# Feed-forward of eight tiles instead of four kept in SBUF and computed among and behind the last experts, the last stage's steps laid out one by one

**Profiler page.** How to read it: one execution, slowest core, us unless ns; L and a number is a source line. 1 busy time by engine, 2 the same in 40 slices (tenths; PEclk the granted TensorE clock), 3 DMA queues, 4 the chain that set the end, 5 groups by cost and what they waited for, 6 DMA issues and landing times.

```text
span 572.2 us, 16500 instructions
## 1 busy us (share of the span) xinstructions
PE 520.3 (91%) x5456; PEld 400.2 (70%) x5456; DVE 384.5 (67%) x1463; ACT 310.3 (54%) x1012; POOL 322.5 (56%) x390
## 2 busy tenths in 40 slices
PE   3899899999999999999999999999999999999600
PEld 1657787778887777888777788887876666767400
DVE  2036877797797979778797978876768253344253
ACT  1244658575584857558485755858356321423123
POOL 3466807676776857677685867764132241345334
PEclk9599999999999999999999999999999999999955
DMA  9905620211111101011010101006100225896583
GB/s 248 236 18 147 133 85 14 89 43 58 44 53 50 42 20 41 27 40 26 28 41 9 41 20 39 24 12 195 34 12 10 82 54 150 215 224 119 88 276 115
DMA packets 61603, 45.84 MB, mean 80 GB/s; under 512 B 16630, under 2 KB 60162, under 8 KB 61568
## 3 DMA queue, kind: packets, MB, share of 16 engines
q1 hardware_dynamic: 54608, 40.20, 24.5%
q0 software_dynamic: 5376, 4.36, 4.3%
q10 hardware_dynamic: 1584, 0.84, 0.5%
HBM read 29.08 MB, written 19.83 MB: 85 GB/s over the span
## 4 chain that ended last, share of the span: by engine, by line
PE 85%; POOL 4%; DVE 3%; DMA 3%; issue 2%; ACT 1%; ACTq 1%; SPq 1%; POOLq 0%; DVEq 0%
PE bank L610 13%; PE bank L738 11%; PE bank L767 9%; PE bank L756 5%; PE bank L721 5%; PE bank L715 5%; PE bank L615 5%; PE bank L799 3%; PE bank L821 3%; PE bank L810 3%; PE bank L835 3%; PE bank L656 3%; PE bank L645 3%; PE bank L681 3%; PE bank L848 2%; PE bank L620 2%
## 5 line engine op out<-in xcount | busy, mean ns | idle before, releaser
L1318 ACT ACTIVATE prob_b<-score_b,negmax_b 128x128 f32<-128x128 f32 x256 | 99.3, 397 | 72.2 <-DVE negmax_b L1753 72.2
L2161 POOL DMA_INDIRECT slots_dram<-row,slot_no x64 | 65.2, 1019 | 71.0 <-DVE slot_no L1828 54.5
L2101 POOL TENSOR_TENSOR qk_rs<-qk_ms,minus_half 128x16 f32<-128x16 f32 x32 | 94.8, 2964 | 2.7
L1753 DVE CUSTOM_DVE_ANT_0 score_b<-bank,mask_b 128x128 f32<-128x128 f32 x256 | 56.5, 286 | 29.7 <-PE bank L738 29.3
L767 PE MATMUL bank<-wvo,att_bT 128*128 128x256 f32 x256 | 59.6, 384 | 0.2 <-ACT att_bT L1331 0.2
L767 PEld LDWEIGHTS bank<-wvo,att_bT 128*128 128x128 f32 x256 | 47.4, 190 | 9.1 <-ACT att_bT L1331 1.1
L2139 POOL TENSOR_SCALAR_AFFINE_SELECT prob_a<-prob_a 128x512 f32<-128x512 f32 x64 | 45.0, 738 | 13.9 <-ACT prob_a L1280 13.9
L1318 ACT ACTIVATION_READ_ACCUMULATOR prob_b<-score_b,negmax_b 128x1 f32 x256 | 50.1, 196 | 0.0
L1763 DVE TENSOR_TENSOR prob_b<-prob_b,rec_b 128x512 f32<-128x512 f32 x64 | 46.3, 724 | 2.2
L2181 POOL DMA_INDIRECT y_dram<-e_out,ex x16 | 24.8, 1553 | 37.2 <-issue 19.1
L1325 ACT ACTIVATE prob_bT<-bank 128x512 f32<-128x512 f32 x64 | 37.0, 606 | 7.2 <-PE bank L610 5.6
(11 more groups left out here) (172 smaller groups left out, 1204.9 us busy)
## 6 DMA issues: line engine op xcount, KB each, us to landing
ew<-in_ew SPq DMA_DIRECT2D x12, 352.0 KB
slots_dram<-ex SPq DMA_DIRECT2D x16, 136.5 KB
ex<-slots_dram SPq DMA_DIRECT2D x16, 136.5 KB, 3.0
ewd<-in_ewd SPq DMA_DIRECT2D x12, 176.0 KB
xT<-in_xT SPq DMA_DIRECT2D x16, 128.0 KB, 2.1
ctxT<-in_ctxT SPq DMA_DIRECT2D x16, 128.0 KB
x_in<-in_x SPq DMA_DIRECT2D x16, 128.0 KB
y_dram<-row SPq DMA_DIRECT2D x16, 128.0 KB, 1.8
```

What stands on the lines that cost most here:

```text
L1318: ins = eng.activation(prob_b[:, h, :], score_b[:, h, :], ACT.Exp, bias=negmax_b[:, h:h + 1], scale=-1.0, accum_out=den_b[:, h:h + 1])
L1753: ins = eng.tensor_tensor_reduce(score_b[:, h, :], bk_sb[g][:, P * j:P * j + P], mask_b[:, :], -SCALE_B, 3.0e38, ALU.add, ALU.min, negmax_ ...
L2101: eng.tensor_tensor(out, eps_tile, minus_half[:, 0:n], ALU.pow).then_inc(done_s, 1)
L2161: eng.indirect_dma_start(out=slots_dram[:, :], out_offset=bass.IndirectOffsetOnAxis(ap=slot_no[:, k:k + 1], axis=0), in_=row[:, :], in_off ...
```

**Starting point.**

- time, median of 3 runs (lowest to highest): 575.39 us (574.78 to 577.44)
- profiled execution, its own time: 573.95 us
- its span in the trace: 572.2 us
- TensorE matmul busy: 520.3 us (91%)
- VectorE busy: 384.5 us (67%)
- GpSimd busy: 322.5 us (56%)
- ScalarE busy: 310.3 us (54%)
- HBM read, written: 29.08 MB, 19.83 MB

**Task.**

```python
def ffn(x):
    scores = softmax(x @ gate_w.T)
    topk_w, topk_i = top_k(scores, 4); topk_w /= topk_w.sum(-1)
    # each expert takes its first 128 tokens: buf (token numbers), wbuf (weights)
    xg = xpad[buf]
    mid = silu(xg @ w_gate) * (xg @ w_up)
    eout = (mid @ w_down) * wbuf[..., None]
    y = zeros.at[buf].add(eout)
    shared = (silu(x @ sw_gate) * (x @ sw_up)) @ sw_down
    return y + shared
x = layernorm(x + attn(x))
x = layernorm(x + xattn(x, ctx, seg))
return layernorm(x + ffn(x))
```

**Modification.** F_STORED goes from 12 to 8, so the rows of tiles 8 to 15 stay in SBUF and are added there, and y_dram[1] gets four more stores of zeros at the start. One unit's blocks that ran ahead of the experts now run among them, and most of the last unit's run at the end. The loads of the sums no longer wait for the last f_out: each waits for its array's scatters, and those of the second array also for the last f_gate and f_upper, whose input's space they take. The loops of the last stage become single steps (load_sum, finish_shared, finish_stats, finish_root, finish_scale, store_out) that each engine's list orders, the loads and f_ steps between them. The PSUM banks of the f_ and d_ steps are dealt out anew, and the steps ahead of and behind the hardware loop stand in another order on every engine; the loop itself is unchanged. In the cut diff, TensorE's lists are shown from the last router step to the first experts and from d_project(10) to the end.

```diff
-F_STORED = NTOK // P - F_TILES
+F_STORED = NTOK // P - 2 * F_TILES
...
-        bk_fg = [bank[2], bank[6]]
-        bk_fu = [bank[4], bank[7]]
-        bk_fd = [bank[7], bank[1]]
-        bk_dx = [bank[3], bank[5]]
-        bk_dg = [bank[2], bank[4]]
-        bk_dm = [bank[0], bank[0]]
-        bk_do = [bank[7], bank[1]]
+        bk_fg = [bank[5], bank[6]]
+        bk_fu = [bank[7], bank[2]]
+        bk_fd = [bank[3], bank[7]]
+        bk_dx = [bank[6], bank[1]]
+        bk_dg = [bank[0], bank[3]]
+        bk_dm = [bank[2], bank[1]]
+        bk_do = [bank[2], bank[4]]
...
+            tokens = "(g j p) c -> g p j c"
+
+            def load_sum(n, g):
+
+                eng.wait_ge(d_added[n], 16 * E // 2)
+                if n == 1:
+                    eng.wait_ge(f_up_psum, SB * F_UNITS)
+                    eng.wait_ge(f_gate_psum, SB * F_UNITS)
+                yv = y_dram[n][0:NTOK, :].rearrange(tokens, p=P, j=FJ)
+                eng.dma_start(fin_in[n][g].rearrange("p (j c) -> p j c", c=CM), yv[g]).then_inc((y0_in, y1_in)[n][g], 16)
+
+            def store_out(g):
+                eng.wait_ge(e_done, g + 1)
+                ov = y_out.rearrange("b s c -> (b s) c").rearrange(tokens, p=P, j=FJ)
+                eng.dma_start(ov[g], fin_out[g].rearrange("p (j c) -> p j c", c=CM)).then_inc(final_out, 16)
...
-            tokens = "(g j p) c -> g p j c"
-            ov = y_out.rearrange("b s c -> (b s) c").rearrange(tokens, p=P, j=FJ)
-            eng.wait_ge(f_down, TILES)
-            for n, y_in in enumerate((y0_in, y1_in)):
-                eng.wait_ge(d_added[n], 16 * E // 2)
-                yv = y_dram[n][0:NTOK, :].rearrange(tokens, p=P, j=FJ)
-                for g in late_groups + early_groups if n == 0 else range(FG):
-                    eng.dma_start(fin_in[n][g].rearrange("p (j c) -> p j c", c=CM), yv[g]).then_inc(y_in[g], 16)
-            for g in range(FG):
-                eng.wait_ge(e_done, g + 1)
-                eng.dma_start(ov[g], fin_out[g].rearrange("p (j c) -> p j c", c=CM)).then_inc(final_out, 16)
+            load_sum(0, 3)
+            load_sum(0, 4)
+            load_sum(0, 1)
+            load_sum(0, 5)
+            load_sum(0, 2)
+            load_sum(0, 0)
+            load_sum(1, 0)
+            load_sum(1, 5)
+            load_sum(1, 1)
+            load_sum(1, 3)
+            load_sum(1, 2)
+            load_sum(1, 4)
+            store_out(0)
+            load_sum(0, 6)
+            load_sum(0, 7)
+            load_sum(1, 7)
+            store_out(1)
+            load_sum(1, 6)
+            store_out(2)
+            store_out(3)
+            store_out(4)
+            store_out(5)
+            store_out(6)
+            store_out(7)
...
+            c_ranks(15)
+            eng.wait_ge(f_y, 1)
+            f_out(2)
+            eng.wait_ge(f_y, 2)
+            f_out(3)
+            f_gate(4)
+            eng.wait_ge(f_y, 4)
             f_upper(4)
+            eng.wait_ge(f_mid, 4)
             f_gate(5)
             f_upper(5)
-            c_turn(15)
             eng.wait_ge(f_mid, 5)
-            f_upper(6)
-            c_router(15)
+            f_gate(6)
+            eng.wait_ge(f_mid, 6)
+            d_turn(0)
             f_out(4)
+            d_turn(1)
+            d_gate_up(0)
+            d_gate_up(1)
+            d_turn(2)
             f_out(5)
-            eng.wait_ge(f_y, 5)
+            d_turn(3)
...
+            d_project(10)
+            f_gate(8)
+            eng.wait_ge(d_xT, 14)
+            d_turn_mid(11)
+            d_gate_up(13)
+            eng.wait_ge(d_out, 11)
+            d_turn_mid(12)
             d_turn(14)
-            eng.wait_ge(d_mid, 12)
-            d_gate_up(13)
-            eng.wait_ge(d_midT, 11)
-            d_turn_mid(11)
-            d_project(10)
+            d_project(11)
             d_turn(15)
-            d_project(11)
-            d_turn_mid(12)
+            d_project(12)
+            eng.wait_ge(d_mid, 14)
+            f_out(8)
+            eng.wait_ge(d_xT, 16)
+            d_turn_mid(13)
             d_gate_up(14)
-            eng.wait_ge(d_midT, 13)
-            d_turn_mid(13)
-            d_project(12)
+            f_out(9)
+            eng.wait_ge(f_y, 9)
+            d_gate_up(15)
+            eng.wait_ge(d_out, 12)
             d_project(13)
             d_turn_mid(14)
-            d_gate_up(15)
-            eng.wait_ge(d_out, 13)
+            f_gate(9)
+            d_turn_mid(15)
             d_project(14)
+            f_out(10)
+            eng.wait_ge(f_y, 10)
+            f_out(11)
+            eng.wait_ge(d_out, 15)
+            f_upper(9)
+            d_project(15)
+            f_gate(10)
+            eng.wait_ge(f_y, 12)
+            f_upper(10)
+            eng.wait_ge(f_mid, 10)
             f_gate(11)
-            d_turn_mid(15)
             f_upper(11)
-            d_project(15)
             f_out(12)
-            eng.wait_ge(d_out, 16)
             f_out(13)
             eng.wait_ge(f_y, 13)
             f_out(14)
...
+            def finish_scale(g):
+                eng.wait_ge(e_rstd, g + 1)
+                for j in range(FJ):
+                    cols = slice(CM * j, CM * j + CM)
+                    ins = eng.activation(fin_out[g][:, cols], fin_in[0][g][:, cols], ACT.Identity,
+                                         bias=fin_bias[:, g, j:j + 1], scale=fin_rstd[:, g, j:j + 1])
+                ins.then_inc(e_done, 1)
...
+            f_gate_exp(10)
             f_gate_exp(11)
+            finish_scale(0)
             f_result(12)
             f_result(13)
+            finish_scale(1)
+            finish_scale(2)
             f_result(14)
+            finish_scale(3)
             f_result(15)
-
-            for g in range(FG):
-                eng.wait_ge(e_rstd, g + 1)
-                for j in range(FJ):
-                    cols = slice(CM * j, CM * j + CM)
-                    ins = eng.activation(fin_out[g][:, cols], fin_in[0][g][:, cols], ACT.Identity,
-                                         bias=fin_bias[:, g, j:j + 1], scale=fin_rstd[:, g, j:j + 1])
-                ins.then_inc(e_done, 1)
-
+            finish_scale(4)
+            finish_scale(5)
+            finish_scale(6)
+            finish_scale(7)
...
+            def finish_shared(g):
+
+                eng.wait_ge(y0_in[g], 16)
+                eng.wait_ge(f_y, FJ * (g + 1))
+                fin = fin_in[0][g]
+                eng.tensor_tensor(fin, fin, y_shared[g], ALU.add).then_inc(e_sum, 1)
+
+            def finish_stats(g):
+                eng.wait_ge(y0_in[g], 16)
+                eng.wait_ge(y1_in[g], 16)
+                if g in late_groups:
+                    eng.wait_ge(e_sum, late_groups.index(g) + 1)
+                then = link(eng, chain_e_norm, 2 * g)
+                fin = fin_in[0][g]
+                then(eng.tensor_tensor(fin, fin, fin_in[1][g], ALU.add))
+                for j in range(FJ):
+                    ins = eng.bn_stats(fin_stats[:, g, j, :], fin[:, CM * j:CM * j + CM])
+                then(ins)
+                for j in range(FJ):
+                    ins = eng.bn_aggr(fin_mv[:, g, j, :], fin_stats[:, g, j, :])
+                ins.then_inc(e_var, 1)
...
-                for j in range(FJ):
-                    ins = eng.bn_aggr(fin_mv[:, g, j, :], fin_stats[:, g, j, :])
-                ins.then_inc(e_var, 1)
+            finish_shared(4)
+            finish_shared(5)
+            finish_stats(0)
+            finish_stats(1)
+            finish_stats(2)
+            finish_stats(3)
+            finish_stats(4)
+            finish_stats(5)
+            finish_shared(6)
+            finish_shared(7)
+            finish_stats(6)
+            finish_stats(7)
...
+            def finish_root(g):
+
+                eng.wait_ge(e_var, g + 1)
+                then = link(eng, chain_e_rstd, 2 * g)
+                eng.tensor_scalar(fin_neg[:, g, :], fin_mv[:, g, :, 0], -1.0, None, ALU.mult)
+                then(eng.tensor_scalar(fin_var[:, g, :], fin_mv[:, g, :, 1], LN_EPS, None, ALU.add))
+                then(eng.tensor_tensor(fin_rstd[:, g, :], fin_var[:, g, :], minus_half[:, 0:FJ], ALU.pow))
+                eng.tensor_tensor(fin_bias[:, g, :], fin_neg[:, g, :], fin_rstd[:, g, :], ALU.mult).then_inc(e_rstd, 1)
```

More of the change, by code:

```diff
@@ L212, in layer @@
         fin_in = (cut((score_b, prob_b)), cut((x2T_all,)))
-        early_groups, late_groups = list(range(F_STORED // FJ)), list(range(F_STORED // FJ, FG))
+        late_groups = list(range(F_STORED // FJ, FG))
         y_shared = [t[:, :] for t in (qk_cos, qk_sin, qk_rot, qk_sq)] + cut((prob_a,))
@@ L517, in _ @@
                 store_rows(i - 4)
+            load_gate_up(0)
+            load_seg(15)
+            swap_latents(14)
             load_ctx(15)
-            load_gate_up(0)
+            load_x(15)
+            keep_input(12)
+            load_down(0)
+            store_rows(12)
+            load_down(1)
             load_gate_up(1)
-            load_down(0)
```

(321 more changed lines are left out.)

402 lines of the change are left out of this document (171 added, 231 removed).

**Forecast.** TensorE, full in the body, does no work from 545 to 560 us, so the gain lies at the end: 9.5 us earlier issue plus 3 us faster landing, 575.4 - 12.5 = 562.9 us; predicted 563 us, range 555 to 570.

**Effect.** The edit saved 1.5% of the run time.

The kernel after takes 566.88 us (median of 4 runs, 564.61 to 568.60) against 575.09 us beside it: ratio 0.9853, 95% interval 0.9817 to 0.9890. That is 8.2 us or 1.5% less.

What follows compares the result with a forecast made beforehand.

Steps and rivals of the forecast that it cites:

- the issue and the landing of the second array: Loads of the sums: second array issued near 534 us, 9.5 us earlier, first landing in 3 instead of 5.93 us.
- The last two groups: Tail: their feed-forward ends near 545 us, so they join the chain of GpSimd's roots in time.
- that moving four blocks brings the last product 6.9 us sooner: End of the experts: four 1.73 us blocks moved behind d_project(15) bring that product and the last scatters 6.9 us sooner.
- The rival: Among the experts: with less feed-forward left, TensorE waits 1 us for each of 16 experts, giving 579 us; slower chance 0.05.
- the tail behind the first sum: End: stays as before, GpSimd's eight roots running from 551.42 to 565.1 us before, and 7 us following.

Runs made afterwards that it cites:

- two other kernels with the same steps so far: New kernel with four blocks back ahead of the last product (first d_turn 466.62 us; 570.49 us), and with the old wait back (467.57 us; 579.13 us).
- the kernel with few weights: Old kernel with new waits and the last unit's blocks behind the last expert, experts 8 to 15 loading only 8 partitions of each weight array: 567.68 us, ratio 0.9863.

**Why the prediction was right, and where its steps were not.**

The forecast was 563 us, within 555 to 570, and faster; the kernel took 566.9 us, 8.2 us less than before. The range held it, but one step was incomplete and one term too small.

**The main cause.** The second array's rows are loaded from 535.0 us instead of 543.5 us, and the first sum of the last stage starts at 537.8 instead of 549.6 us. Three parts of the change bear on it. The first two were each taken away by themselves; the third was not taken away cleanly:
- The loads no longer wait for the last f_out. With that wait put back into the new kernel, it took 579.1 us.
- Four feed-forward blocks run behind the last expert's product. With these back ahead of it, 570.5 us.
- The third unit's feed-forward runs among the experts, so that they start at 464.8 instead of 479.6 us (466.6 and 467.6 in two other kernels with the same steps so far). With that unit ahead of the experts again, 578.4 us, and TensorE idle 6.2 of 50 us in their stage; but in that variant the load queue also stood still for 21 us, so its loss is not the unit's alone.

The new waits alone in the old kernel gave a ratio of 0.994, the new waits with the blocks behind 0.998, the whole change 0.985. The new order of the start, the middle and the banks wins nothing without the new wait (579.1 us); whether the rest would win as much without that order was not run. That the third unit can lie among the experts goes with the eight tiles kept in SBUF: experts' scatters into the second array start only when the rows stored there have landed, so those rows must be ready early, and kept rows need not be. That is read from the program; no run puts the third unit there with four tiles kept.

**Right: the issue and the landing of the second array.** The forecast had them issued near 534 us, by the end of the last gate and up product, and landing in 3 us. They were issued at 535.0 us, and the first sum started 2.8 us later. The limit was the other of the two waits, that for the last scatter: issued at 528.8 us, it landed 6.2 us later, beside the first array's loads. The last two groups joined the chain of roots in time, as forecast, though their feed-forward ended at 547.6 and not near 545 us.

**Incomplete: that moving four blocks brings the last product 6.9 us sooner.** The last scatter did come 6.4 us sooner (535.2 to 528.8 us), and some of that is luck: with the old wait put back, which leaves the steps up to this scatter as they are, it was issued at 531.6 us, since that run's start was slower. The reason given, TensorE's work moved by its own length, holds in the new kernel: with the four blocks back, the scatter came 70.6 instead of 64.0 us behind the experts' first step. In the old kernel, with the rows of four tiles kept in SBUF, it does not. There the same four blocks and a fifth moved behind left the last scatter at 535.8 us: TensorE then waited 3.5 us for slots and 2 us for VectorE. The step counted TensorE's work as the only limit of the experts' stage, where TensorE was indeed 100% busy. The DMA share of 0.89 from 490 to 520 us was the second limit, right behind it: with about 4 MB of weight loads left out as well, that four-tile kernel fell from a ratio of 0.998 to 0.986. What the change does is to begin these transfers 12 to 15 us earlier and spread them over 64 instead of 56 us; from 490 to 520 us the DMA share is then 0.77 with TensorE full.

**The rival was real, and met by the change.** The way to the other side was that TensorE would wait among the experts for want of feed-forward, at 1 us for each. In the kernel after it waits for nothing there. In the two variants with the third unit ahead of the experts and the last one behind, it does, some 6 us in each. The step took less feed-forward *ahead of* the experts for a danger; here it is what let their stage begin earlier.

**Mis-sized: the tail behind the first sum.** It was to stay as long as before. GpSimd's eight roots took 16.3 us instead of 13.9, 2.4 us more. Of that 1.1 us is a wait for VectorE, which waited 1.2 us for group 1's rows: the queue loads group 5 between group 0 and group 1. The rest lies in single GpSimd operations that run beside VectorE's additions: fin_bias takes 0.75 us from 551.94, under an addition from 551.98 to 552.64, where it takes 0.20 us alone. Before, only the first root met that. The Trainium skill's page "SBUF — State Buffer", section "SBUF: two separate sides", says that a VectorE operation with two SBUF inputs and a GpSimd operation that reads SBUF lock a shared port pair against each other, the first to start holding it for its whole length. The trace agrees in part: the stretched operation ends 0.05 us behind the addition. But a root's longest operation, fin_rstd, ran beside such an addition in the kernel before, and neither was longer than elsewhere (0.72 and 0.66 us):

```profile
554.30 0.72 POOL L2261 TENSOR_TENSOR fin_rstd<-fin_var,minus_half 128x2 f32<-128x2 f32 x1
```

```profile
554.53 0.66 DVE L2081 TENSOR_TENSOR score_b<-score_b,x2T_all 128x512 f32<-128x512 f32 x1
```

**The sum.** Forecast 12.5 us. The spans give 11.7 - 2.4 = 9.3 us, the medians 8.2. The 1.1 us between them is the luck of the profiled run of after, which is the fastest of its four; the difference between runs of one kernel arises at the start (last part).

**What to carry to other kernels.**

When one engine is 100% busy in a stage, look for the second limit before taking its work out: here, beside a DMA share of 0.89, 8.6 us of TensorE's work less made the stage 1 us shorter. Such a stage may still begin earlier. Work that the transfers need not wait for served as filler among them here, and keeping its result on chip, instead of in the array that a scatter adds to, is, by the program, what made it free to move. Count all waits that the first use at the end has (here the last product, the landing of the last scatter and the buffer's last reader): removing one gains only the distance to the next. Before reading a difference of a few us between two profiled runs, subtract what they differ by already where their steps are still the same.

**What the runs showed of the hardware.**

TensorE's granted clock at the start differs from run to run. In these windows, first of the profiled run of before, then of after, it is near 1.2 GHz (0.50) in all but the last, where it is at 2.4 GHz (1.00) with TensorE busy 4.73 of the 5 us against 4.30:

```profile
20.00:25.00 5.00, 3.45 (x16) 2.33 (x16) 0.69 (x1) 1.61 (x4) 0.61 (x1) 0.50 1.11 273
25.00:30.00 5.00, 4.30 (x37) 2.65 (x36) 0.00 (x0) 2.35 (x5) 0.98 (x2) 0.50 0.18 39
```

```profile
20.00:25.00 5.00, 4.13 (x21) 2.56 (x25) 0.00 (x0) 1.68 (x3) 1.11 (x3) 0.56 1.07 300
25.00:30.00 5.00, 4.73 (x48) 2.60 (x44) 0.69 (x1) 3.15 (x6) 3.58 (x8) 1.00 0.04 7
```

Of two kernels with the same steps up to the first d_turn, the new one and the same with the old wait, one profiled run reached it 2.8 us later, with the clock at 0.50 from 20 to 25 us and 0.66 from 25 to 30, against 0.56 and 1.00. The clock of these windows does not settle it alone: the kernel before and the same with the new waits had 0.50 and 1.00 from 25 to 30 us and reached their first d_turn 0.1 us apart (479.55 and 479.44 us). Late in a run the clock can fall too: in the kernel with few weights TensorE was busy 3.34 us of the 5 to 530 us, and in the next 5 us, busy throughout, the granted clock was 0.70. By estimate (5 us at 0.70 instead of 1.00) that cost 1.5 us of TensorE's work.

A scatter of 128 rows took 3.8 us to land with no load beside it (issued at 537.26 us in the new kernel with the four blocks back, over 5 us behind the last load's issue) and 6.2 us with six loads of 256 KB issued around it. The Trainium skill's page "DMA: Bandwidth & Descriptors", section "Queues, rings and completion order", says that a DMA engine serves the queues that have work in turn, packet by packet; the scatter's longer landing beside the loads of another queue agrees with that.
